# Graph layers on one core: SyncE fetches twelve of the convolution's 832 row columns by register-addressed transfers, with another copy order and other zero products between the loops

**Trace summary.** One profiled execution on the slowest core, in us unless ns is written; L12 is line 12 of the kernel. 1 busy time (PEld: TensorE's weight loads), 2 busy tenths in 40 slices (PEclk: granted clock), 3 DMA queues, 4 the chain that ended last, 5 costly groups with the idle time before them and its releaser, 6 DMA issues.

```text
span 2439.7 us, 42293 instructions
## 1 busy us (share of the span) xinstructions
PE 1348.3 (55%) x7757; PEld 1210.7 (50%) x7758; DVE 1462.2 (60%) x5281; ACT 850.7 (35%) x2683; POOL 1597.9 (65%) x1695
## 2 busy tenths in 40 slices
PE   0254566766776677667777544444454444444433
PEld 0133466666776667666775544444443333333332
DVE  9999666766776777666667544444444444334344
ACT  8752356665665445455545200000002200020002
POOL 0000577777777777777774377777777777777774
PEclk9966577766676777777767555555555555555555
DMA  2011222222222222222221211111111111111112
GB/s 58 0 49 47 84 79 78 78 79 79 79 78 79 79 79 79 79 79 78 79 79 54 57 40 39 39 40 40 39 40 40 40 39 40 40 40 40 39 40 65
DMA packets 91726, 140.65 MB, mean 58 GB/s; under 512 B 41200, under 2 KB 64112, under 8 KB 91664
## 3 DMA queue, kind: packets, MB, share of 16 engines
q0 software_dynamic: 67120, 124.14, 19.1%
q1 hardware_dynamic: 23552, 14.73, 2.0%
q10 hardware_dynamic: 992, 1.14, 0.1%
HBM read 128.85 MB, written 11.05 MB: 57 GB/s over the span
## 4 chain that ended last, share of the span: by engine, by line
POOL 59%; issue 21%; DVE 12%; PE 3%; ACT 2%; DMA 2%; ACTq 1%; DVEq 0%; POOLq 0%; SPq 0%
POOL arena L514 31%; POOL arena L499 28%; DVE arena L1232 4%; DVE arena L1233 4%; DMA arena<-kv_table,partner 1%; PE psC L996 1%; DMA arena<-g_table,pair 1%; ACT arena L661 1%; PE psB L966 0%; PE psC L1136 0%; ACT arena L549 0%; ACT H L755 0%; PE psB L847 0%; DVE sums L1477 0%; PE psB L1083 0%
## 5 line engine op out<-in xcount | busy, mean ns | idle before, releaser
L514 POOL DMA_INDIRECT arena<-g_table,pair x832 | 787.7, 947 | 307.9 <-issue 304.3
L499 POOL DMA_INDIRECT arena<-kv_table,partner x832 | 789.0, 948 | 253.5 <-issue 248.6
L1136 PE MATMUL psC<-arena,hot 128*128 x1760 | 439.3, 432 | 579.2 <-SPq L442 552.7
L1136 PEld LDWEIGHTS psC<-arena,hot 128*128 128x128 f32 x1760 | 390.0, 327 | 634.2 <-issue 634.2
L1477 DVE TENSOR_TENSOR sums<-sums,psC 128x100 f32 (+1 forms) x1760 | 444.6, 253 | 408.4 <-PE psC L1136 311.7
L996 PE MATMUL psC<-dst_i,hot 128*128 128x100 f32 x1760 | 337.8, 353 | 231.7 <-DVE dst_i L1531 231.3
L996 PEld LDWEIGHTS psC<-dst_i,hot 128*128 128x128 f32 x1760 | 297.5, 255 | 252.7 <-issue 222.3
L966 PE MATMUL psB<-Q,hotT 128*128 x1768 | 326.0, 345 | 54.7 <-issue 27.9
L966 PEld LDWEIGHTS psB<-Q,hotT 128*128 128x128 f32 x1768 | 302.0, 257 | 65.5 <-issue 65.5
L661 ACT COPY arena<-arena 128x192 f32 x880 | 244.5, 350 | 215.5 <-SPq L428 208.0
L1453 DVE TENSOR_SCALAR hot<-iota_n,key_l 128x128 f32<-128x128 f32 x880 | 199.9, 297 | 111.7 <-issue 111.7
(11 more groups left out here) (235 smaller groups left out, 1509.7 us busy)
## 6 DMA issues: line engine op xcount, KB each, us to landing
arena<-kv_table,partner POOLq DMA_INDIRECT x832
arena<-g_table,pair POOLq DMA_INDIRECT x832, 2.4
kv_table<-hot SPq DMA_DIRECT2D x10, 480.0 KB, 2.9
g_table<-arena SPq DMA_DIRECT2D x10, 240.0 KB, 2.3
out_x<-arena SPq DMA_DIRECT2D x3, 576.0 KB
list<-pair ACTq DMA_DIRECT2D x1, 832.0 KB, 3.4
rows<-list SPq DMA_DIRECT2D x1, 768.0 KB, 4.9
out_x<-arena SPq DMA_DIRECT2D x1, 528.0 KB
```

The source lines that it names most:

```text
L499: nc.gpsimd.indirect_dma_start(out=kv_ring[:, n % RING, :], out_offset=None, in_=table, in_offset=bass.IndirectOffsetOnAxis(ap=partner[:, ...
L514: nc.gpsimd.indirect_dma_start(out=ring[:, n % RING, :], out_offset=None, in_=table, in_offset=bass.IndirectOffsetOnAxis(ap=pair1[:, n, 1: ...
L1136: mm = nc.tensor.matmul(psC[p][:, j * D:(j + 1) * D], hot[:, g, j, :], row, start=True, stop=True)
```

**Starting point.**

| what | value |
|---|---|
| time, median of 3 runs | 2438.27 us (2437.24 to 2441.68) |
| the profiled execution: time, span | 2441.64 us, 2439.7 us |
| PE busy | 1348.3 us (55%) |
| DVE busy | 1462.2 us (60%) |
| ACT busy | 850.7 us (35%) |
| POOL busy | 1597.9 us (65%) |
| chain that ended last | POOL 59%; issue 21%; DVE 12%; PE 3%; ACT 2%; DMA 2% |
| second loop | from 1375.7 us to about 2420 us |
| mean granted clock | 0.63 |

**Task.**

```python
def reference(x, src, dst, qW, kW, vW, W_gcn, b_gcn, W_lin, b_lin):
    h = relu(layernorm(x))
    q = (h[src] @ qW).reshape(e, 4, 24)
    k = (h[dst] @ kW).reshape(e, 4, 24)
    v = (h[dst] @ vW).reshape(e, 4, 24)
    exp_s = exp(clip(sum(q * k, -1), -10, 10))
    w = exp_s / (segment_sum(exp_s, src)[src] + 1e-8)
    x = x + h + segment_sum(w[:, :, None] * v, src).reshape(n, 96)
    h = relu(layernorm(x))
    # the convolution adds one more loop at each node
    g = h @ W_gcn
    deg = segment_sum(1, dst); dinv = 1 / sqrt(deg)
    agg = segment_sum(g[src] * dinv[src] * dinv[dst], dst)
    return x + mish(agg + b_gcn + h @ W_lin + b_lin)
```

**Modification.** Of each round of 64 columns but the first, the last column is no longer gathered by GpSimd: SyncE loads its list of 128 row numbers into `src_i`, and then, in sixteen steps of eight rows, reads the numbers into registers and issues one transfer a row, into one of four side places behind the ring. It does so one round ahead, between the waits that it passes on to TensorE. VectorE's list of places gives the side place for these columns (five more instructions for each half of the list). In the first round the last column goes to a side place too, by GpSimd. Between the loops ScalarE copies a turned group in the middle of an activation group, and TensorE runs 44 zero products for 32, 12 for 16, and two more after each group's products.

```diff
+    SIDES = 4
+    STEP = P // ROUND
+    ROUNDS = ROWS // RING
...
-    SPIN = 32
+    SPIN = 44
...
-        ring = arena[:, NS * D:NS * D + RING * D].rearrange("p (t d) -> p t d", d=D)
+        ring = arena[:, NS * D:NS * D + (RING + SIDES) * D].rearrange("p (t d) -> p t d", d=D)
...
+        side_list = src_i[0:1, 0:4 * P]
...
-            with sp.Fori(0, ROWS // TPI) as i:
-                for g in range(GPI):
-
-                    sp.wait_ge(s_got[1][g], i * 64 + 64)
+            side_regs = [sp.alloc_register(f"side_pair{j}") for j in range(2 * STEP)]
+
+            def load_side_list(m, odd):
+
+                sp.dma_start(side_list[:, odd * 2 * P:(odd + 1) * 2 * P],
+                             by_row[bass.ds(m * RING + RING - 1, 1), :]).then_inc(s_side_list[odd], 16)
+
+            def side_step(place, odd, q):
+
+                at = odd * 2 * P + q * 2 * STEP
+                sp.load(side_regs, side_list[:, at:at + 2 * STEP])
+                for j in range(STEP):
+                    node = sp.snap(side_regs[2 * j + 1], min_val=0, max_val=NS * P - 1)
+                    p = q * STEP + j
+                    sp.dma_start(ring[p:p + 1, RING + place, :], g_table[bass.ds(node, 1), :]).then_inc(s_side[odd], 16)
+
+            def arrivals(m, phase, first, lists, fetch):
+
+                if lists:
+                    load_side_list(m + 2, phase % 2)
+                if fetch:
+                    odd = (phase + 1) % 2
+                    sp.wait_ge(s_side_list[odd], (m // 2 + 1) * 16 if first else m * 8 + (16 if odd else 8))
+                    sp.sem_inc(s_side_seen, 1)
+                for q in range(ROUND):
+                    g = q % GPI
+                    quads = 64 * (q // GPI + 1)
+                    if first:
+                        sp.wait_ge(s_got[1][g], quads)
+                    elif g < GPI - 1:
+                        sp.wait_ge(s_got[1][g], m * (GPI * 64) + quads)
+                    else:
+                        sp.wait_ge(s_got[1][g], m * (GPI * 64 - 16) + (quads + 16 if q < ROUND - 1 else quads))
+                    if q == ROUND - 1 and not first:
+                        sp.sem_inc(s_side_seen, 1)
+                        sp.wait_ge(s_side[phase % 2], m * (8 * P) + phase % 2 * (8 * P))
                     sp.sem_inc(s_arrived, 1)
+                    if fetch:
+                        side_step((phase + 1) % SIDES, odd, q)
+
+            for h in range(2):
+                sp.wait_ge(s_tab[1][h], 16 * (NS // PER))
+            sp.wait_ge(s_degr, 1)
+            load_side_list(1, 1)
+            arrivals(0, 0, True, True, True)
+            with sp.Fori(0, ROUNDS // SIDES - 1) as k:
+                for n in range(1, SIDES + 1):
+                    arrivals(k * SIDES + n, n, False, True, True)
+            for m in range(ROUNDS - SIDES, ROUNDS):
+                arrivals(m, m, False, m + 2 < ROUNDS, m + 1 < ROUNDS)
...
                     for j in range(GRP):
                         n = q * GRP + j
+                        if n % RING == RING - 1 and n > RING:
+                            continue
                         nc.gpsimd.indirect_dma_start(
-                            out=ring[:, n % RING, :], out_offset=None, in_=table,
+                            out=ring[:, RING if n == RING - 1 else n % RING, :], out_offset=None, in_=table,
...
-            for n, (b0, b1) in enumerate(NORMS):
-                if n + 1 < len(NORMS):
-                    root_of1(n + 1)
-                if n + 2 < len(NORMS):
-                    activate1(n + 1)
-                while kept_t < len(TURN4) and TURN4[kept_t][1] <= b1:
+            for n in range(1, len(NORMS) + 1):
+                turned_by = NORMS[n - 1][1]
+                if n < len(NORMS):
+                    root_of1(n)
+                if n < len(NORMS) - 1:
+                    b0, b1 = NORMS[n]
+                    act.wait_ge(s_scale1, n + 1)
+                    activate1(b0, (b0 + b1) // 2)
+                    if kept_t < len(TURN4) and TURN4[kept_t][1] <= turned_by:
+                        keep_turned4(kept_t)
+                        kept_t += 1
+                    activate1((b0 + b1) // 2, b1).then_inc(s_act[1], 1)
+                while kept_t < len(TURN4) and TURN4[kept_t][1] <= turned_by:
                     keep_turned4(kept_t)
...
             products4(0)
-            spin(SPIN // 2)
+            spin(12)
             turn4(1)
             for t in range(1, len(TURN4)):
                 if t + 1 < len(TURN4):
                     turn4(t + 1)
                 products4(t)
+                if t + 2 < len(TURN4):
+                    spin(2)
...
-                nc.vector.tensor_scalar(slot, slot, RING - 1, None, ALU.bitwise_and).then_inc(done, 1)
+                if k == 0:
+                    nc.vector.tensor_scalar(slot, slot, RING - 1, None, ALU.bitwise_and).then_inc(done, 1)
+                else:
+                    place, on_side = side_edge
+                    v.link(nc.vector.tensor_scalar(place, slot, RING.bit_length() - 1, SIDES - 1,
+                                                   ALU.arith_shift_right, ALU.bitwise_and))
+                    v.link(nc.vector.tensor_scalar(slot, slot, RING - 1, None, ALU.bitwise_and))
+                    v.link(nc.vector.tensor_scalar(on_side, slot, float(RING - 1), None, ALU.is_equal))
+                    v.link(nc.vector.scalar_tensor_tensor(out=place, in0=place, scalar=float(RING), in1=slot,
+                                                          op0=ALU.add, op1=ALU.subtract))
+                    v.link(nc.vector.tensor_tensor(place, place, on_side, ALU.mult))
+                    nc.vector.tensor_tensor(slot, slot, place, ALU.add).then_inc(done, 1)
```

More of the change, by code:

```diff
@@ L247, in gnn_kernel @@
         sign_late = src_f[:, GRP * D + 2 * GRP * HEADS:GRP * D + 2 * GRP * HEADS + NCOL // 2].bitcast(BF16)
+        side_list = src_i[0:1, 0:4 * P]
+        side_edge = [hf[96:97, NTP + n * HT:NTP + (n + 1) * HT].bitcast(I32) for n in (1, 2)]
         msg = dst_f[:, 0:2 * GRP * MSG].rearrange("p (n t m) -> p n t m", n=2, t=GRP)
@@ L274, in gnn_kernel @@
         s_chain_rows = sem("tile_rows_float")
-        s_pln = sem("result_chain")
         s_ln = sem("layer_norm0_chain")
@@ L328, in gnn_kernel @@
         s_dinv = sem("degree_inverse_root")
-        s_pstage = [sem("p_staged0"), sem("p_staged1")]
         s_pT = [sem("p_turned0"), sem("p_turned1")]
@@ L367, in gnn_kernel @@
         s_fin = sem("result_made")
+        s_side_list = [sem("side_row_list_even"), sem("side_row_list_odd")]
+        s_side = [sem("side_row_arrived_even"), sem("side_row_arrived_odd")]
+        s_side_seen = sem("side_row_waits_passed")
         s_out = sem("result_stored")
@@ L508, in gathers_by_row1 @@
                     if q >= GPI:
-                        pool.wait_ge(s_got[1][q % GPI], q // GPI * 64)
+                        skipped = q // ROUND - 1 if q % GPI == GPI - 1 and q >= 2 * ROUND else 0
+                        pool.wait_ge(s_got[1][q % GPI], q // GPI * 64 - skipped * 16)
                     if q >= ROUND:
@@ L749, in root_of1, with activate1 @@
                 nc.scalar.activation(rstd[:, cut], var[:, cut], ACT.Sqrt, bias=eps[:, 0:1]).then_inc(s_root[1], 1)
-            def activate1(n):
-                act.wait_ge(s_scale1, n + 1)
-                for b in range(*NORMS[n]):
+            def activate1(b0, b1):
+                for b in range(b0, b1):
                     ins = nc.scalar.activation(H[:, b, :], X[:, b, :], ACT.Relu, scale=scale_n[:, b:b + 1],
                                                bias=shift_n[:, b:b + 1])
-                ins.then_inc(s_act[1], 1)
+                return ins
             def keep_turned4(t):
@@ L774, in _ @@
             act.wait_ge(s_list1, 16)
+            root_of1(0)
+            act.wait_ge(s_scale1, 1)
+            activate1(*NORMS[0]).then_inc(s_act[1], 1)
             kept_t = kept_u = 0
[L776 to L779, removed]
-            for n, (b0, b1) in enumerate(NORMS):
-                if n + 1 < len(NORMS):
-                    root_of1(n + 1)
-                if n + 2 < len(NORMS):
-                    activate1(n + 1)
-                while kept_t < len(TURN4) and TURN4[kept_t][1] <= b1:
+            for n in range(1, len(NORMS) + 1):
[11 more added lines that the diff above has]
+                while kept_t < len(TURN4) and TURN4[kept_t][1] <= turned_by:
                     keep_turned4(kept_t)
@@ L1120, in load_slots @@
                 pe.load(regs[0:TPI], tile_slot[1][:, bass.ds(i * TPI, TPI)])
-                return [pe.snap(r, min_val=0, max_val=RING - 1) for r in regs[0:TPI]]
+                return [pe.snap(r, min_val=0, max_val=RING + SIDES - 1) for r in regs[0:TPI]]
             def convolve(i, first, skip):
```

**Effect.** The edit saved 0.56% of the run time.

The changed kernel takes 2425.88 us (median of 5 runs, 2425.21 to 2427.58) against 2439.24 us for the kernel before on the same chips: 13.4 us less, ratio 0.9944 with a 95% interval of 0.9932 to 0.9955. It was forecast at 2421.5 us, 17 us less than 2438.3.

The account below looks back on a forecast made before the run. GpSimd's gathers were taken to set the second loop's pace, 1.25 us each. From 2438.3 us, 15.0 for 12 gathers and 2.0 between the loops gave 2421.3; predicted 2421.5 us, range 2413 to 2438.

Parts of the forecast that it names:

- The main cause: Second loop: GpSimd's gathers cost 1.25 us each and set the pace; taking 12 out saves 15.0 us.
- SyncE would keep up: Second loop: SyncE has 0.62 us for each one-row transfer with its register work and needs an estimated 0.4 to 0.55 us.
- The way to the other side: Second loop: at 0.7 us a row on SyncE, rounds take 89.6 us, about 2551 us in all; slower by over 0.2%: 0.17.
- Two microseconds between the loops: Between the loops: copying turned rows in the middle of an activation starts the products earlier; the whole put at 2 us less.
- the zero products' own cost: Between the loops on TensorE: zero products cost about 0.2 to 0.45 us each in front of the real ones.
- the clock as a possible gain: Between the loops: the zero products may hold up the clock, which was 0.50 over 1362 to 1372 us.

**Why the prediction was right in its direction and its main term, and wrong on the stage between the loops.**

**The main cause.** In the second loop GpSimd issues one gather after another, 1.25 us each, and this sets the time, as forecast. The change hands 12 of 832 gathers to SyncE. From the first to the last gather the loop takes 1025.9 us instead of 1040.7, 14.8 us less; 12 x 1.25 = 15.0 us were forecast. The whole kernel takes 13.4 us less, where 17 were forecast: 2 us of the rest is the stage between the loops, below, and in the traces another 1.2 us lies ahead of it. That this is the whole of the gain, within the spread of the runs, is shown by two kernels: with the fetches alone 2425.68 us, the same as with the full change (2425.88), and with the copy order and the zero products alone 2440.0 us, the same as before (2439.2). The Trainium skill, "DMA: Bandwidth & Descriptors", in its rules for kernel authors, says that spreading transfers over SyncE, ScalarE and GpSimd brings no bandwidth and "only saves sequencer issue time". The trace agrees on the issue time: a gather costs 1.25 us before and after, and the gain is that of the issues taken from GpSimd. No run here tries to gain bandwidth that way.

**SyncE would keep up.** The forecast gave SyncE 0.62 us for each of its 128 transfers a round and estimated 0.4 to 0.55 us with all register work. It was 4.63 us for a step of eight rows, 0.58 us each, so the estimate was a little low, but the limit held: 1.13 us for the load of sixteen registers, then a transfer every 0.42 us. The estimate began from transfers that issued in 0.22 and 0.25 us; these ones take 0.225 us too, and the rest is the register work around them. The conclusion was right and the step nearer to the edge than it was put: 4.63 of 5.0 us.

**The way to the other side.** A SyncE too slow was named as what could turn the change into a loss, 2551 us at 0.7 us a transfer. That is a real mechanism. With three of eight rows sent as two halves, a step took 5.85 to 5.94 us and the kernel 2611.14 us. The fetches run a round ahead, but the same engine passes on the arrivals, so its issuing delays TensorE, and GpSimd then waits for places in the ring that holds the gathered columns (185.7 us, for 18.3 with the full change). By a sum like the forecast's, 16 steps of 5.9 us against 63 gathers of 1.25 us are 15.6 us a round, and 187 us in twelve rounds; 185 were measured against the changed kernel.

**Two microseconds between the loops.** This step failed. The forecast took 2 us off the stage from VectorE's reciprocal of the weights to the first gather, since copying the turned rows in the middle of an activation should start the products and then the roots earlier. The stage took 53.8 us against 53.7 before, and 52.5 to 53.3 us in three other traces with the same work there, so it gained 0.6 us on the average of the four. VectorE takes six reciprocals in the stage (`scale_n`), each once ScalarE has made a root. The reciprocal of the weights and the fourth of the six, before and then after (start, us, what, in brackets the wait before it):

```profile
1322.01 1.40 DVE L1585 RECIPROCAL sums<-sums 128x200 f32<-128x200 f32 x1
1344.35 0.21 DVE L1617 RECIPROCAL scale_n<-rstd 128x10 f32<-128x10 f32 x1 [0.95 <-ACT rstd L749]
...
1323.22 1.40 DVE L1657 RECIPROCAL sums<-sums 128x200 f32<-128x200 f32 x1
1347.58 0.22 DVE L1689 RECIPROCAL scale_n<-rstd 128x10 f32<-128x10 f32 x1 [2.96 <-ACT rstd L803]
```

In us from the reciprocal of the weights:

| kernel (traces) | fourth | fifth | sixth | first gather |
|---|---|---|---|---|
| old order: before, fetches alone (2) | 22.3, 22.4 | 29.7 | 36.7 | 53.7, 53.8 |
| full change (1) | 24.4 | 30.9 | 37.9 | 53.8 |
| the same work between the loops (3 more) | 23.5 to 24.0 | 30.0 to 30.5 | 38.3 to 39.0 | 52.5 to 53.3 |
| full change, first copy early (1) | 22.2 | 28.7 | 37.4 | 51.6 |
| full change without the twelve zero products (1) | 22.2 | 28.7 | 34.9 | 49.1 |
| full change without the ten pairs (1) | 23.7 | 30.2 | 37.3 | 53.8 |

The idea holds from the fourth group to the fifth, which take 6.5 us for 7.4 in every trace with the new order. It fails before that: the fourth comes 1.1 to 2.0 us later than in the old order. The reason is the first copy. It stood right behind the first activation group and now stands behind four activations of the next one. The first real products start 13.3 us after the reciprocal of the weights instead of 9.3. Behind them stand the twelve zero products, which run from 1338.79 to 1343.50 us, and behind these the next transposes, at 20.1 us instead of 16.6, for which ScalarE waits 2.07 us. The forecast counted the zero products' own cost and did not ask what stands behind them in TensorE's order. With the first copy early again, or with the late copy kept and the twelve left out, the fourth is back at 22.2 us. How much of that reaches the first gather is less sure, as each is one trace: 51.6 us lies 0.9 to 2.2 us under the four with the late copy and the twelve, 49.1 us lies 3.4 us or more under them.

The rest of the stage goes by TensorE's clock. From the sixth reciprocal to the first gather it takes 17.0 us in the old order, at a clock of 0.50. In the new order it takes 14.2 to 14.3 us in the five traces with a clock of 0.99 or 1.00, 15.9 us at 0.89 (the full change) and 16.5 us at 0.66 (without the ten pairs). Where the way from the fifth to the sixth took 8.3 to 8.7 us for 7.0, the clock there was 0.65 to 0.68. So the new order loses ahead of the fourth reciprocal, and often at the sixth, most of what it gains elsewhere. The forecast named the clock as a possible gain and gave it no term of its own.

**What stays open.** The changed kernel's trace comes to the reciprocal of the weights 1.2 us later than the one before. That is not put down to the change: two executions of the same changed program differ by 3.1 us there, and the kernel with only the copy order and the zero products, which has no new instruction ahead of that point but the zero products, came there 1.9 us later than the kernel before. The five more instructions of VectorE for each half of the list of places run at 911 to 935 us, during the first loop; what they cost alone was not tried. Why the twelve zero products and the clock together gave 52.5 us in one trace and 53.8 in another is not settled either. Nor is it shown how often the kernel without the twelve would keep its 49.1 us.

**What to carry to other kernels.**

When one engine's issuing sets the pace of a loop, count the issues: each that goes to an engine with time to spare was worth its full period here, 1.25 us. Work out first what a step costs the engine that takes them, loads and address registers included, against the period of what it replaces, and look at what else that engine does: where it also passes on signals, three more transfers to each eight turned a gain of 13 us into a loss of 172. Filler work for the clock goes where nothing on the path stands behind it in the same engine's order; moving the instruction in front of it moves the filler too.

**What the runs showed of the hardware.**

- A load of sixteen registers on SyncE takes 1.14 us (192 of them, 1130 to 1303 ns, median 1136). The Trainium skill, "DMA: Bandwidth & Descriptors", in its section on latency and other measured facts, has a floor of about 600 ns for this instruction; these loads, of sixteen registers each, lie above it.
- A register-addressed transfer of one row of 384 bytes takes SyncE 0.225 us to issue, and one goes out every 0.42 us with the register instructions around it. Its length doesn't show: with three rows of eight in halves of 192 bytes, a step of eleven took 1.2 to 1.3 us more than one of eight, 0.41 to 0.44 us for each further transfer.
- 1536 further transfers in the loop left the pace of GpSimd's gathers as it was, 1.252 us before and 1.253 us after.
- Pairs of zero products kept TensorE's clock up between the loops: over the last 20 us before the second loop it was 0.91 to 0.93 with a pair behind each group's products (five traces), 0.67 without the pairs, and 0.54 from 1356 to 1376 us in the kernel before. Without the twelve ahead of them it was 1.00 (one profile).
